# Scaling attention outputs with one spreading product instead of two pairs of transposes, and moving two copies to another queue

### What does this kernel compute?

```python
# per layer: 12 heads of 16, window of 196 tokens, C = 192
attn = (q * HD ** -0.5) @ k.T + rel_h + rel_w     # per window and head
out = softmax(attn) @ v                           # normalized by the sum of exponentials
x = x + out @ proj_w + proj_b
x = x + gelu(layernorm(x) @ up_w + up_b) @ down_w + down_b
```

### What was edited?

A constant matrix `spreader` is made once from the identity by reordering its columns. One product with `o_nat` puts the 64 output rows of a quad on partitions 0 to 63 and, on partitions 64 to 127, the sum that belongs to each. VectorE takes the reciprocal of the lower half (64 x 256) and multiplies the upper half by it, straight into `oT`. The transposes, `o_tok` and ScalarE's copy are gone. The quads alternate between the halves of bank 7. In layer 2 the two copies of r's high part for the second quad are issued by ScalarE.

```diff
-            def reciprocals(l, j):
-                need(dve, "z_mm", l, j + 1)
-                v.reciprocal(inv_sum[:, j, :, :], bank[7][:, 0:TOK].rearrange("p (t e n) -> p t e n", t=TILES, e=4)[:, :, :, HD])\
-                    .then_inc(S["inv_sum"], 1)
-
-            def divide(l, j):
-                need(dve, "inv_sum", l, j + 1)
-                v.tensor_tensor(o_tok[:, j, :, :].rearrange("p t (e c) -> p t e c", e=4),
-                                bank[7][:, 0:TOK].rearrange("p (t e n) -> p t e n", t=TILES, e=4)[:, :, :, 0:HD],
-                                inv_sum[:, j, :, :].unsqueeze(3).to_broadcast([128, TILES, 4, HD]), ALU.mult).then_inc(S["o_tok"], 1)
+            def invert(l, j):
+                need(dve, "spread", l, j + 1)
+                v.reciprocal(o_inv[:, j, :], bank[7][64:128, TOK * (j % 2):TOK * (j % 2) + TOK]).then_inc(S["inverse"], 1)
+
+            def place_o(l, j):
+                need(dve, "inverse", l, j + 1)
+                rows = 64 * (j % 2)
+                v.tensor_tensor(oT[rows:rows + 64, j // 2, :], bank[7][0:64, TOK * (j % 2):TOK * (j % 2) + TOK], o_inv[:, j, :], ALU.mult)\
+                    .then_inc(S["oT"], 1)
...
-            def transpose_o(l, j):
+            def spread_o(l, j):
+
                 need(pe, "o_copy", l, j + 1)
                 need(pe, "oT", l, j)
-                for t in range(TILES):
-                    last = t_.transpose(bank[7][:, 128 * t:128 * t + 128], o_nat[:, j, 128 * t:128 * t + 128], ident[:, :])
-                last.then_inc(S["z_mm"], 1)
-
-            def transpose_out(l, j):
-                need(pe, "o_tok", l, j + 1)
-                for t in range(TILES):
-                    last = t_.transpose(bank[7][0:64, TOK + 128 * t:TOK + 128 * t + 128], o_tok[:, j, t, :], ident[:, :])
-                last.then_inc(S["oT_mm"], 1)
+                pe.wait_ge(spreader_ready, 1)
+                at = TOK * (j % 2)
+                t_.matmul(bank[7][:, at:at + TOK], spreader[:, :], o_nat[:, j, :], start=True, stop=True)\
+                    .then_inc(S["spread"], 1)
...
                 for a in range(2):
                     r_high(l, 1, a)
+                if l:
+                    for a in range(2):
+                        need(act, "r_hi", 1, 2 + a + 1)
+                        act.dma_start(of(q_aug, 1)[BIAS + 2 * a:CLASS:4, :, :].bitcast(F32), st_r[1][0:4 * WS, a, 0, :].bitcast(F32))\
+                            .then_inc(r_by_act, 16)
```

More of the change, by code:

```diff
@@ L186, in build @@
         o_nat = sb("o_nat", [128, QUADS, TOK])
-        inv_sum = sb("inv_sum", [128, QUADS, TILES, 4])
-        o_tok = sb("o_tok", [128, QUADS, TILES, 4 * HD])
+        spreader = sb("spreader", [128, 128])
+        o_inv = sb("o_inv", [64, QUADS, TOK])
         oT = sb("oT", [128, 2, TOK])
@@ L214, in build @@
                    s_mm=18, max=18, mt_mm=UNITS, neg=UNITS, st_mm=15, exp=15, pv=UNITS, o_copy=3,
-                   z_mm=3, inv_sum=3, o_tok=3, oT_mm=3, oT=3, proj=2, x1=2, x2=2, x2_mm=4, x2_dve=2, x2_act=2,
+                   spread=3, inverse=3, oT=3, proj=2, x1=2, x2=2, x2_mm=4, x2_dve=2, x2_act=2,
                    up=MC, gelu=MC, down=2,
@@ L221, in build @@
         preset = sem("preset")
+        spreader_ready = sem("spreader_ready")
+        r_by_act = sem("r_by_act")
         darkened = sem("darkened")
@@ L275, in landed_bias @@
         def landed_bias(eng, l, j):
+            if (l, j) == (1, 1):
+                eng.wait_ge(r_by_act, 32)
+                eng.wait_ge(r_in["sp"][1], 32)
+                eng.wait_ge(r_in["pool"][1], 64)
+                return
             for way, copies in COPIES.items():
@@ L337, in _ @@
                 for copy in COPIES["sp"]:
-                    send(sp, "sp", l, copy)
+                    if l == 0 or copy[0:2] != ("r", 1):
+                        send(sp, "sp", l, copy)
                 if l == 0:
@@ L435, in _ @@
                     send(pool, "pool", l, copy)
+                if l == 0:
+                    g_.tensor_copy(spreader[:, :].rearrange("p (h e d) -> p h e d", h=2, e=4),
+                                   ident.rearrange("p (e h d) -> p h e d", e=4, h=2)).then_inc(spreader_ready, 1)
+                    pool.wait_ge(spreader_ready, 1)
                 if l + 1 < LAYERS:
@@ L584, in _ @@
                         if cut(U) and 3 <= U and t == 1:
-                            reciprocals(l, quad(U) - 1)
-                            divide(l, quad(U) - 1)
+                            invert(l, quad(U) - 1)
+                            place_o(l, quad(U) - 1)
                 for t in range(TILES):
@@ L746, in copy_o @@
                 s.activation(o_nat[:, j, :], bank[4][:, 0:TOK], ACT.Copy).then_inc(S["o_copy"], 1)
[L748 to L751, removed]
             def keep_x1(l, t):
@@ L827, in _ @@
                             copy_o(l, quad(U) - 1)
-                        if cut(U) == 0 and 4 <= U and t == 3:
-                            place_o(l, quad(U) - 2)
                 warm(ACT.Gelu)
@@ L1153, in _ @@
                             values(l, U - 4 + t)
-                        if U in (4, UNITS) and t == 3:
-                            transpose_out(l, quad(U) - 2)
                         if cut(U) and 3 <= U and t == 1:
-                            transpose_o(l, quad(U) - 1)
+                            spread_o(l, quad(U) - 1)
                         if U == UNITS + 1 and t == 0:
@@ L1162, in _ @@
                         if U == UNITS + 2 and t == 0:
-                            transpose_out(l, QUADS - 1)
                             project_out(l, 1)
```

### What does the profiler show before the change?

One profiled execution on the slowest core, in us unless ns is written; L12 is line 12 of the kernel. 1 busy time (PEld: TensorE's weight loads), 2 busy tenths in 40 slices (PEclk: granted clock), 3 DMA queues, 4 the chain that ended last, 5 costly groups with the idle time before them and its releaser, 6 DMA issues.

```text
span 114.4 us, 2814 instructions; the slowest of 8 cores (113.3 to 114.4 us)
## 1 busy us (share of the span) xinstructions
PE 103.7 (91%) x1078; PEld 84.4 (74%) x1078; DVE 56.9 (50%) x167; ACT 67.8 (59%) x170; POOL 40.0 (35%) x77
## 2 busy tenths in 40 slices
PE   6989997999999899998899999999989999998770
PEld 4767885886878577896687778796857789986660
DVE  5666686895611281015354789761118401147472
ACT  3759589797796453448385359979646341055810
POOL 7685999700056365003069990000003000000000
PEclk9999999999999999999999999999999999999999
DMA  2830556728899999200035775000000000000002
GB/s 85 168 91 11 163 182 192 223 59 113 152 328 296 319 311 369 97 0 0 0 88 186 196 212 121 0 0 0 6 0 0 0 6 0 0 3 0 6 0 69
DMA packets 6643, 11.59 MB, mean 101 GB/s; under 512 B 1462, under 2 KB 4990, under 8 KB 6502
## 3 DMA queue, kind: packets, MB, share of 16 engines
q1 hardware_dynamic: 5264, 8.76, 27.2%
q0 software_dynamic: 1280, 2.53, 8.0%
q10 hardware_dynamic: 86, 0.12, 0.5%
HBM read 6.65 MB, written 0.20 MB: 60 GB/s over the span
## 4 chain that ended last, share of the span: by engine, by line
PE 80%; DVE 9%; ACT 6%; issue 3%; DVEq 0%; ACTq 0%
PE bank L1077 10%; PE bank L1010 8%; PE bank L1085 7%; PE bank L1027 6%; PE bank L944 5%; PE bank L983 5%; PE bank L1093 4%; PE bank L980 4%; PE bank L955 3%; PE bank L1098 3%; DVE neg_max L517 3%; PE bank L924 3%; PE bank L1066 3%; PE bank L1041 2%; PE bank L1216 2%
## 5 line engine op out<-in xcount | busy, mean ns | idle before, releaser
L517 DVE TENSOR_REDUCE neg_max<-bank 98x2 f32<-98x392 f32 (+1 forms) x36 | 20.4, 603 | 5.8 <-PE bank L983 4.3
L742 ACT ACTIVATE PT<-bank 98x392 f32<-98x392 f32 (+1 forms) x30 | 14.4, 511 | 3.2 <-PE bank L1010 2.5
L388 POOL TENSOR_TENSOR rstd<-veps,half_pow 128x1 f32<-128x1 f32 x8 | 4.4, 555 | 30.1 <-DVE veps L472 30.0
L1010 PE MATMUL bank<-q_aug,k_aug 127*98 127x196 f32 (+1 forms) x96 | 14.5, 270 | 0.0
L1010 PEld LDWEIGHTS bank<-q_aug,k_aug 127*98 127x98 f32 (+1 forms) x96 | 11.7, 177 | 0.8 <-ACT PT L742 0.6
L1077 PE MATMUL bank<-yT,w_up 128*128 128x256 f32 (+1 forms) x48 | 10.9, 381 | 0.5 <-DVE yT L533 0.5
L1077 PEld LDWEIGHTS bank<-yT,w_up 128*128 128x128 f32 (+1 forms) x48 | 8.9, 189 | 2.2 <-DVE yT L533 1.0
L983 PE MATMUL bank<-k_aug,q_aug 127*98 127x196 f32 x48 | 9.0, 287 | 1.3 <-DVE neg_max L517 0.7
L770 ACT ACTIVATE hidden<-bank 128x256 f32<-128x256 f32 x12 | 4.6, 384 | 7.3 <-PE bank L1077 7.3
L983 PEld LDWEIGHTS bank<-k_aug,q_aug 127*98 127x98 f32 x48 | 5.9, 164 | 4.0 <-DVE neg_max L517 3.1
L291 POOL DMA_DIRECT2D q_aug<-st x12 | 6.6, 555 | 4.9 <-DVE st L499 4.9
(11 more groups left out here) (124 smaller groups left out, 200.3 us busy)
## 6 DMA issues: line engine op xcount, KB each, us to landing
w_up<-in_w_up SPq DMA_DIRECT2D x2, 768.0 KB, 10.7
w_down<-in_w_down SPq DMA_DIRECT2D x2, 576.0 KB, 12.7
w_mix<-in_w_mix SPq DMA_DIRECT2D x1, 1032.0 KB, 16.7
k_aug<-st POOLq DMA_DIRECT2D x16, 64.0 KB, 2.4
q_aug<-st SPq DMA_DIRECT2D x12, 64.0 KB, 2.4
q_aug<-st POOLq DMA_DIRECT2D x12, 64.0 KB, 2.4
q_aug<-st_r SPq DMA_DIRECT2D x12, 56.0 KB
q_aug<-st_r POOLq DMA_DIRECT2D x12, 56.0 KB, 2.4
```

The source lines that it names most:

```text
L517: v.tensor_reduce(dst, src.rearrange("p (r m) -> p r m", r=2), AX.X, ALU.max, negate=True).then_inc(S["max"], 1)
L742: s.activation(PT[0:rows, p % PT_SLOTS, 0:m], bank[P2_BANK[p % 3]][0:rows, 0:m], ACT.Exp).then_inc(S["exp"], 1)
L1010: last = t_.matmul(b[0:keys, at:at + m], of(k_aug, j)[0:ROWS, e, c + keys * k:c + keys * k + keys], of(q_aug, j)[0:ROWS, e, c:c + m], star ...
```

### What were the times without the change?

| what | value |
|---|---|
| median of 2 runs | 116.23 us (115.98 to 116.48) |
| the profiled execution's own time | 116.25 us |
| its span on the slowest core | 114.4 us |
| cores' spans | 113.3 to 114.4 us |
| tensor engine busy | 103.7 us (91%) |
| VectorE busy | 56.9 us (50%) |
| ScalarE busy | 67.8 us (59%) |
| GpSimd busy | 40.0 us (35%) |
| chain that ended last | 80% tensor engine, 9% VectorE, 6% ScalarE, 3% issue |

### What was expected?

It took the chain of waits at each layer's attention end, through tensor engine, VectorE and ScalarE, as the bound. Projection delays of 0.7 us per layer gave +1.4, moved copies 0 to -0.2: 117.6 us, range 115.6 to 119.0.

### Did it help?

New time over old: 1.0562, so slower.

| what | before | after |
|---|---|---|
| median | 116.48 us (115.98 to 116.69, 10 runs) | 123.6 us (122.03 to 133.74, 11 runs) |
| ratio | | 1.0562, 95% interval 1.0511 to 1.0612 |
| span by core | 113.3 to 114.4 us | 117.3 to 121.8 us |
| VectorE busy on the slowest core | 56.9 us | 67.4 us |
| granted clock by core (1 is full) | 1.000, one core 0.997 | 0.958 to 1.000 |

The change made the kernel 7.1 us slower by the medians (6.5 us by the ratio), and 123.6 us lies above the range that was forecast. The spans, the busy time and the clocks are those of one profiled execution.

The account below looks back on a forecast made before the run.

Parts of the forecast that it names:

- Its direction: Whole kernel: slower, 117.6 us; chance 0.32 of slower by over 2%, 0.54 of within 2%.
- the wait that it described: End of each layer's attention: third quad's product waits for the second quad's oT, delaying the projection's second half.
- A reciprocal of 256 columns costs 1.75 us, since its excess is paid per element: Scaling on VectorE: 42 ns excess over 8 columns makes 6.3 ns per element, about 1.75 us; paid once, 0.47 us.
- at 8 cycles per element: Slower price for the wide reciprocal; the time would lie near the top of the range, 119.0 us.
- The two reciprocals serialize: End of attention: second and third quads' reciprocals run one after the other; VectorE has no maxima left there.
- The projection's second half starts 0.7 us later per layer: End of layer 1's attention: start at 40.0 us, not 39.28; both layers together +1.4 us.
- 0.45 to 0.48 us from the two transposes: Scaling chain: time from a quad's product start to its reciprocal, 0.48 us for the second quad, 0.45 for the third.
- the 0.34 us that its missing transposes back save: Scaling chain: dropping the second pair of transposes saves 0.34 us for each of the first two quads.
- The moved copies bring 0 to 0.2 us: Layer 2: r's copies issued by ScalarE from 64.1 us, about when SyncE ended; counted as 0 to -0.2 us.
- The rival, 113.8 us if the reciprocal were cheap: Scaling: excess paid once, projection starts near 38.1, 1.2 us earlier per layer; chance 0.14 of faster by over 2%.

### Why was the prediction wrong?

It forecast 117.6 us, 115.6 to 119.0, and 123.6 us came out. Its direction held, and so did the wait that it described, but its size fell far short: one effect was left out, one term was too small and one had the wrong sign.

The main cause is the reciprocal over 64 x 256 elements that VectorE now makes for each quad, and the pause in which the tensor engine waits for it. With a plain copy of the same shape in its place, which leaves the normalization out, all else as in the changed kernel, the kernel took 116.81 us instead of 123.6. The 6.8 us between them come in two parts: waiting, and a lower clock of the tensor engine after the wait.

- **A reciprocal of 256 columns costs 1.75 us, since its excess is paid per element: right.** It took 1759 ns. The 208 ns for 8 columns, 42 more than a plain access would take, carried the price. One sum beside it is wrong: at 8 cycles per element a reciprocal would take 0.5 us more, and the four that the tensor engine waits for, two per layer, 2.1 us more, so by the prediction's own working the time would be 119.7 us, above its range and not near the top. The Trainium skill (VectorE: DVE Perf Modes, section "First, the fixed hardware budget") says that the reciprocal is an iterative divide with a repeat count of 8; read as 8 cycles for each of 256 elements, this would come to over 2.1 us, an estimate from that page and its clock of 0.96 GHz. The slope measured here, 6.25 ns per element, decides, and it is lower.
- **The two reciprocals serialize, as the third quad's product waits for the second quad's `oT`: right.** The product waits 0.49 us for it. With the copy in place of the reciprocal this wait does not occur.
- **The projection's second half starts 0.7 us later per layer: too small, 1.3 to 1.5 us.** The failed term is the time from the start of the product to that of the reciprocal. The prediction took over 0.45 to 0.48 us from the two transposes; the spreading product in fp32 over 256 columns needs 34.65 - 33.94 = 0.71 us, and it is paid for the second and the third quad, 0.5 us per layer. Besides, the first quad's product takes 0.51 us of the chain where its two transposes took 0.27, which gives back most of the 0.34 us that its missing transposes back save.
- **The moved copies bring 0 to 0.2 us: wrong in sign.** Alone they made the kernel 0.4 us slower (116.89 against 116.47 us, ratio 1.0024, 0.9999 to 1.0048). ScalarE's second issue ended 0.4 us after SyncE's did before, counted on one core, and the second quad's scores in layer 2 came later after the first scores by 0.5 us on the mean of the eight cores. The prediction compared only the estimated ends of the issues.
- **The lower clock was left out: the step that failed, 3.8 us.** The forecast treated the tensor engine's wait as lost time only, though the kernel already holds products without a use in other waits (`keep_warm`). After the wait of 1.65 us ahead of the projection, the clock of some cores stood at 1.2 GHz for 3 to 7 us, and the projection's end, the steps after it and the first products of the MLP ran at half speed. With 15 products without a use in this wait, and the reciprocal as long as before, every core of the profiled execution stayed at 0.997 or above, and the kernel took 119.78 us instead of 123.6. Over all executions 69 of 96 cores had a mean clock below 0.99 in the changed kernel, and 1 of 32 with the wait filled. In the changed kernel's profiled execution one core of eight had no fall (span 117.3 us), five had one (118.2 to 119.5) and two had one in each layer (121.5 and 121.8). The time is that of the slowest core, so the core with most falls sets it. The Trainium skill (TensorE: Matmul & The Clock Gate, section "What's actually happening") says that the lower rate is the default and that activity releases it. The filled wait, after which all eight cores kept the full rate, agrees with that.
- **The rival, 113.8 us if the reciprocal were cheap: too good.** With the copy in its place the projection's second half started 0.6 us earlier than before the change, and not 1.2 (layer 2, core 0, counted from the second quad's scores). The rest fits the spreading product, which takes about 0.24 us more than the two transposes for each of the three quads.

The sum as it stands: 116.5 + 3.3 (waits, the moved copies' 0.4 among them) + 3.8 (clock) = 123.6 us. By the ratios, 1.0562 and 1.027 with the wait filled, the shares are 3.1 and 3.4 us. The medians take in executions with more falls, and some whose device time exceeded the slowest core's span by up to 3.4 us instead of 1.8 to 1.9, which no run explains.

Open stays why some cores keep the full clock after the same wait of 1.65 us. It is also open whether the moved copies do good beside the new scaling: with the copies back on SyncE four executions took 124.5, 124.8, 127.3 and 130.5 us, not less, and two of eight cores had another fall in layer 2 after a pause ahead of the third quad's scores. The waits themselves did not grow by it: cores at full clock had a mean span of 116.9 us, against 117.1 with the moved copies.

### What carries over to other kernels?

Compare an operation that is moved to another layout by its elements per partition: the old reciprocal had 8 of them and the new one 256, and each further one cost 6.25 ns, though both serve the same quad. Before a wait of a microsecond and more is put on the tensor engine, ask what the stage after it costs at half the clock, and on a kernel timed by its slowest core count every core and every such wait as an occasion. To tell the two costs of a wait apart, fill it with work without a use: what comes back is the clock, what stays is the wait.

### What did the runs show that was not expected?

- In the changed kernel with the copies back on SyncE, pauses of 0.86 and 1.13 us ahead of the third quad's scores in layer 2 were followed by the lower clock on two cores. In the changed kernel core 2 paused 0.89 us ahead of the second quad's scores, at 72 us, and kept the full clock. The pauses of 0.49 us, with the later wait filled, were not followed by it on any of the 8 cores profiled. So the length of a pause alone does not decide it.
- A fall that begins in the wait lasts beyond it: on one core the windows show a granted clock of 0.50 to 0.73 from 40 to 48 us, though the tensor engine was busy almost without a break from 40.3 us on.
- The kernel with a copy in place of the reciprocal had device times 1.9 to 3.2 us above the slowest core's span, and the changed kernel 1.8 to 3.4. The kernel before had 1.8 to 1.9 us, and so had the changed kernel with its wait filled. No run here tells why.
